# Loading the first head pair from another queue, filling the slots place by place, and another order of work in routing

**Trace summary.** How to read it: one execution, slowest core, us unless ns; L and a number is a source line. 1 busy time by engine, 2 the same in 40 slices (tenths; PEclk the granted TensorE clock), 3 DMA queues, 4 the chain that set the end, 5 groups by cost and what they waited for, 6 DMA issues and landing times. The chain is left out here.

```text
span 2322.8 us, 41823 instructions
## 1 busy us (share of the span) xinstructions
PE 2081.9 (90%) x16881; PEld 1169.8 (50%) x16881; DVE 1942.9 (84%) x3710; ACT 1324.6 (57%) x1453; POOL 551.0 (24%) x596
## 2 busy tenths in 40 slices
PE   4579997968999999999999999999999995649998
PEld 3479996533333333333333333333333334549998
DVE  5667775958999999999999999999999925747776
ACT  2333331210777777777777777777777781223332
POOL 5745554851000000000000000000000002645554
PEclk9989998975999999999999999999999997769999
DMA  7634444443000000000010000000001013524443
GB/s 251 225 78 113 122 123 123 158 150 76 6 33 23 22 34 29 15 35 32 11 38 33 9 35 33 18 27 34 25 18 36 13 42 112 173 76 103 104 113 73
DMA packets 99299, 161.01 MB, mean 69 GB/s; under 512 B 15524, under 2 KB 70116, under 8 KB 95972
## 3 DMA queue, kind: packets, MB, share of 16 engines
q1 hardware_dynamic: 78980, 124.35, 15.9%
q0 software_dynamic: 17664, 27.41, 6.0%
q10 hardware_dynamic: 2464, 6.60, 0.7%
HBM read 94.15 MB, written 67.85 MB: 70 GB/s over the span
## 5 line engine op out<-in xcount | busy, mean ns | idle before, releaser
L1391 DVE TENSOR_REDUCE mx<-pM 128x1 f32<-128x512 f32 x2032 | 1274.7, 684 | 38.0 <-PE pM L981 37.1
L1378 ACT ACTIVATE big<-pS 128x1024 f32<-128x1024 f32 x1024 | 1049.5, 1025 | 323.6 <-PE pS L1310 317.7
L1326 PE MATMUL pOv<-big,vh 128*32 128x256 f32 x8192 | 655.4, 392 | 16.0 <-ACT oe L1368 13.2
L981 PE MATMUL pM<-hk,hq 48*128 48x512 f32 x2032 | 588.4, 508 | 11.8 <-DVE mx L1391 3.4
L981 PEld LDWEIGHTS pM<-hk,hq 48*128 48x128 f32 x2032 | 237.4, 187 | 460.8 <-DVE mx L1391 439.4
L1310 PE MATMUL pS<-hq,hk 50*128 50x512 f32 x2048 | 457.8, 402 | 2.2 <-DMA hq<-mt 2.2
L1326 PEld LDWEIGHTS pOv<-big,vh 128*32 128x32 f32 x8192 | 162.2, 108 | 389.5 <-issue 208.5
L1446 POOL CAST mp<-mx 128x16 fp32r<-128x16 f32 x32 | 6.3, 197 | 1289.9 <-DVE mx L1399 1289.9
L871 ACT ACTIVATE hfe<-pHe,b1ce 128x640 f32<-128x640 f32 x128 | 102.0, 796 | 268.8 <-issue 196.2
L1310 PEld LDWEIGHTS pS<-hq,hk 50*128 50x128 f32 x2048 | 223.8, 187 | 19.7 <-issue 19.2
L596 POOL DMA_INDIRECT slots<-rowsr,destr x128 | 127.4, 996 | 50.4 <-issue 37.4
(11 more groups left out here) (160 smaller groups left out, 2697.8 us busy)
## 6 DMA issues: line engine op xcount, KB each, us to landing
W<-L_ffn_w SPq DMA_DIRECT2D x32, 1024.0 KB, 8.1
XEe<-slots SPq DMA_DIRECT2D x16, 645.0 KB, 4.2
qk_parts<-spl SPq DMA_DIRECT2D x16, 512.0 KB, 2.8
qk_parts<-W SPq DMA_DIRECT2D x16, 512.0 KB, 2.8
hq<-qk_parts SPq DMA_DIRECT2D x32, 256.0 KB
hk<-qk_parts SPq DMA_DIRECT2D x32, 256.0 KB
attn<-oe SPq DMA_DIRECT2D x64, 128.0 KB
slots<-empty ACTq DMA_DIRECT2D x8, 645.0 KB, 10.8
```

The source lines that it names most:

```text
L981: return nc.tensor.matmul(bank, q[r:r + QROWS, t * P:(t + 1) * P], k[r:r + QROWS, j * CHUNK:(j + 1) * CHUNK], start=True, stop=True)
L1326: ins = nc.tensor.matmul(pO[32 * j:32 * (j + 1), cols], vh[r // 2][:, u, e, :], pt[u % RING][:, g, e, cols], start=(u == 0 and part == 0), ...
L1378: nc.scalar.activation(pt[u % RING][:, g], pS[:, g], ACT.Exp, scale=DH ** -0.5).then_inc(exped, 1)
L1391: nc.vector.tensor_reduce(out=mx4[q][:, s:s + 1], in_=pM[:, bank[s], :], axis=AX.X, op=ALU.max).then_inc(m_reduced, 1)
```

**Starting point.**

- time, median of 3 runs: 2324.47 us (2321.58 to 2329.32)
- the profiled execution: time, span: 2324.56 us, 2322.8 us
- TensorE busy: 2081.9 us (90%)
- VectorE busy: 1942.9 us (84%)
- ScalarE busy: 1324.6 us (57%)
- GpSimd busy: 551.0 us (24%)

**Computes.**

```python
x = x + 0.5 * ffn(layernorm(x))
x = x + attn(layernorm(x))
x = x + 0.5 * ffn(layernorm(x))

def ffn(xf):                                   # 8 experts, top 2, capacity 640
    topv, topi = top_k(softmax(xf @ w_router + b_router), 2)
    pos = cumsum(onehot(e_flat))[...] - 1      # place of a token within its expert
    keep = pos < cap
    buf = zeros((8, cap, 256)).at[e_flat, pos].add(xf[tok])
    out = gelu(buf @ w1 + b1) @ w2 + b2
    y = zeros.at[tok].add(gate * out[e_flat, pos]) / sum_of_gates

def attn(x):                                   # 2 x 2048 tokens, 16 heads of 16
    q, k, v = rope and split of x @ w_qkv + b_qkv
    return softmax(q @ k.T / 4) @ v @ w_proj + b_proj
```

**Modification.** Three things. In qkv the eight transfers that read back the first pair are issued by ScalarE, four at a time, between its copies, in place of SyncE. In route(0) the slots are filled from SyncE's queue by place (each of five transfers fills 128 places of all eight experts) in place of ScalarE's queue by expert, and a scatter waits for its own place; the spare rows and the bias transpose come later. In both routing stages the engines' order of work within a chunk is another.

```diff
+            def fill(sp, j):
+                if j == 0:
+                    sp.wait_ge(empty_made, 1)
+                places = slots[0:SLOTS, :].rearrange("(e j p) d -> j p e d", e=NE, p=P)
+                sp.dma_start(places[j], empty[:, j:j + 1, :].to_broadcast([P, NE, ROW])).then_inc(filled[j], 16)
+
+            def fill_spare(sp):
+                for m in range(2):
+                    sp.dma_start(resid[m][N:N + CAP, :].rearrange("(p j) d -> p j d", p=P), empty[:, :, 0:D]).then_inc(spare_ready, 16)
...
             def tensor(pe):
-                pe.wait_ge(consts, 1)
-                pe.wait_ge(first_loaded, 48)
                 nc.tensor.transpose(start.bank, b1_nat[:], ident[0:NE * KF, 0:NE * KF]).then_inc(b1_turned, 1)
...
             def scalar(act):
-                act.wait_ge(empty_made, 1)
-                for e in range(NE):
-                    act.dma_start(slots[e * CAP:(e + 1) * CAP, :].rearrange("(p j) d -> p j d", p=P), empty[:]).then_inc(slots_ready, 16)
-                for m in range(2):
-                    act.dma_start(resid[m][N:N + CAP, :].rearrange("(p j) d -> p j d", p=P), empty[:, :, 0:D]).then_inc(spare_ready, 16)
...
                         load(0, 0, 0)
+                        start.sync(sp)
                         load(1, 1, 0)
-                        start.sync(sp)
-                        with sp.Fori(1, NCH // 2) as i:
+                        start.fill(sp, 0)
+                        load(2, 0, 1)
+                        for j in (1, 2, 3):
+                            start.fill(sp, j)
+                        load(3, 1, 1)
+                        start.fill(sp, 4)
+                        for i in range(2, NCH // 2):
                             for q in range(2):
                                 load(2 * i + q, q, i)
+                        start.fill_spare(sp)
                         tables.sync(sp)
...
                     def head():                              # TensorE
...
                         else:
-                            start.tensor(pe)
+                            pe.wait_ge(consts, 1)
                         norm_turn(pe, nb, 0, 0)
+                        if not project:
+                            pe.wait_ge(start.first_loaded, 48)
                         score(0, 0)
+                        if not project:
+                            start.tensor(pe)
...
                             if project and not last:
-                                attend(c + 2, q)
+                                attend(c + 2, q, 0)
+                            prefix(c, q)
+                            if project and not last:
+                                attend(c + 2, q, 1)
                             if not (last and q):
                                 norm_turn(pe, nb, c + 1, 1 - q)
-                            prefix(c, q)
-                            if not (last and q):
                                 score(c + 1, 1 - q)
...
                             c = 2 * i + q                    # ScalarE
-                            if not (last and q):
-                                evacuate(c + 1, 1 - q)
                             act.wait_ge(less_made, c + 1)
...
+                            if not (last and q):
+                                evacuate(c + 1, 1 - q)
...
                     def head():
+                        evacuate(0, 0)
                         if not project:
                             start.scalar(act)
-                        evacuate(0, 0)
...
+                            if m == 0 and k == 0 and c * CT + j < SLOT_TILES:     # GpSimd
+                                pool.wait_ge(filled[c * CT + j], 16)
...
+                            scatter(2 * i + q, q, 0)
                             if not last:
                                 norm_rstd(pool, nb, 2 * i + q + 2, q)
-                            scatter(2 * i + q, q)
+                            scatter(2 * i + q, q, 1)
...
                         norm_stats(nb, steps, 1, 1)          # VectorE
+                        if project:
+                            divide(2, 0, 1)
...
-                            if project and not last:
-                                divide(c + 2, q, i + 1)
+                            choose(c, q)
                             if not (last and q):
                                 normalise(c + 1, 1 - q)
-                            choose(c, q)
+                            place(c, q, i)
                             if not last:
                                 residual(c + 2, q, i + 1)
                                 norm_stats(nb, steps, c + 2, q)
-                            place(c, q, i)
...
+                            if project and c + 3 < NCH:
+                                divide(c + 3, 1 - q, (c + 3) // 2)
...
-                    half = NCH // 2 // B                     # qkv, SyncE
-                    for i in range(half):
-                        store(i, 0, ITEMS)
-
-                    store(half, 0, RING)
-                    for r in range(RING):
-                        sp.wait_ge(stored[r], 16 * (ITEMS // RING) * half)
-                    sp.wait_ge(ones_set, 1)
-                    load_parts(sp, 0, hq0, hk0, hd_loaded[0])
-                    store(half, RING, ITEMS)
-                    for i in range(half + 1, NCH // 2):
+                    for i in range(NCH // 2):
                         store(i, 0, ITEMS)
...
+                    def load_first(e):                       # qkv, ScalarE
+                        if e == 0:
+                            for r in range(RING):
+                                act.wait_ge(stored[r], 16 * (ITEMS // RING) * first)
+                            act.wait_ge(ones_set, 1)
+                        load_parts(act, 0, hq0, hk0, hd_loaded[0], (e,))
...
                             high(n, k % RING, 2 * i + k // RING)
+                            if i == first and k in (FT, FT + 2):
+                                load_first((k - FT) // 2)
```

More of the change, by code:

```diff
@@ L162, in build @@
         w_loaded = pair("w_loaded")
-        slots_ready = sem("slots_ready")
+        filled = [sem(f"filled{j}") for j in range(SLOT_TILES)]
+        meta_ready = sem("meta_ready")
         spare_ready = sem("spare_ready")
@@ L230, in scalar @@
             def scalar(act):
-                act.wait_ge(empty_made, 1)
-                for e in range(NE):
-                    act.dma_start(slots[e * CAP:(e + 1) * CAP, :].rearrange("(p j) d -> p j d", p=P), empty[:]).then_inc(slots_ready, 16)
-                for m in range(2):
-                    act.dma_start(resid[m][N:N + CAP, :].rearrange("(p j) d -> p j d", p=P), empty[:, :, 0:D]).then_inc(spare_ready, 16)
                 act.wait_ge(b1_turned, 1)
                 nc.scalar.activation(b1T[:], start.bank, ACT.Copy).then_inc(b1_out, 1)
-            start.sync, start.gpsimd, start.tensor, start.scalar = sync, gpsimd, tensor, scalar
+            start.sync, start.fill, start.fill_spare = sync, fill, fill_spare
+            start.gpsimd, start.tensor, start.scalar = gpsimd, tensor, scalar
             return start
@@ L509, in _, with attend @@
                 def _(pe):
-                    def attend(c, q):
+                    def attend(c, q, g):
                         pe.wait_ge(o_made, c + 1)
                         wait(pe, x_ready, c)
-                        for j in range(CT):
+                        for j in (2 * g, 2 * g + 1):
                             for k in range(KD):
@@ L541, in head @@
                         if project:
-                            attend(0, 0)
-                            attend(1, 1)
-                        else:
+                            for c in range(2):
+                                for g in range(2):
+                                    attend(c, c, g)
+                        else:
+                            pe.wait_ge(consts, 1)
+                        norm_turn(pe, nb, 0, 0)
+                        if not project:
+                            pe.wait_ge(start.first_loaded, 48)
+                        score(0, 0)
+                        if not project:
                             start.tensor(pe)
-                        norm_turn(pe, nb, 0, 0)
-                        score(0, 0)
                     def body(i, last):
@@ L590, in _, with scatter @@
                 def _(pool):
[L591 to L598, removed]
+                    def scatter(c, q, k):
+                        if k == 0:
+                            pool.wait_ge(routed, c + 1)
+                            hold(pool, row_copied, c + 1, passed[1])
+                        for j in range(CT):
+                            if m == 0 and k == 0 and c * CT + j < SLOT_TILES:
+                                pool.wait_ge(filled[c * CT + j], 16)
+                            nc.gpsimd.indirect_dma_start(
+                                out=slots, out_offset=bass.IndirectOffsetOnAxis(ap=dest[q][:, k, j:j + 1], axis=0),
```

(20 more changed lines are left out.)

**Effect.** Run time went down by 0.5%.

| | before | with the change |
|---|---|---|
| median | 2325.5 us (20 runs, 2319.63 to 2341.1) | 2314.97 us (20 runs, 2309.2 to 2321.96) |
| the profiled execution: time, span | 2324.56 us, 2322.8 us | 2317.33 us, 2315.5 us |
| TensorE, VectorE, ScalarE, GpSimd busy | 2081.9, 1942.9, 1324.6, 551.0 us | 2092.8, 1943.4, 1325.1, 552.2 us |

The ratio is 0.995, with a 95% interval of 0.9938 to 0.9961: 9 to 14 us faster. The prediction was 2298 us, 2286 to 2311.

The account below looks back on a forecast made before the run. Three stages of one serial program, each bounded by something else: ScalarE's stall on a store, the start of GpSimd's scatters, SyncE's load-and-store round. 14 + 7 + 5 = 26 us off 2324.5 gives 2298 us, 8 in 10 between 2286 and 2311.

Parts of the forecast that it names:

- 14 of 18 us back in qkv: Attention's preparation: ScalarE's 22.54 us stop behind the first pair's loads mostly goes; two pauses of some 2.6 us stay.
- 7 us in the first routing stage: Route(0): GpSimd issues scatters without a gap, so only their start can move, from 30.73 to near 22; 7 us expected.
- the first scatter could come near 22 us: Route(0): with the logits' work put first, the first scatter, issued at 30.73 before, could come near 22.
- the fills by place would gate it: Route(0), first scatter: about 5.7 MB go before the fourth fill lands, 14 us at 400 GB/s, longer in smaller packets.
- 5 us in the second routing stage: Route(1): prefix and place before the residual bring each scatter forward some 4 us, once; SyncE's round stays; 5 us expected.

**Why the prediction was wrong.**

The forecast was a gain of 26 us: 14 in attention's preparation (qkv), 7 in the first routing stage, 5 in the second. The medians gained 10.5 us. By the profiles of all kernels that had a part, against those that had not, the three parts brought 5.7 (137.1 to 131.4 us), 3.2 (391.6 to 388.4, with the stage behind it) and 5.2 (141.1 to 135.9): 14 us. The direction, the places and the size of the third term were right; the first two terms were mis-sized, and that took the time out of the range. The main cause is in qkv: the eight loads, though on another queue, still held up the stores, because their shape keeps only a few of the 16 transfer engines busy; with the same bytes as transfers of 128 rows qkv took 116.7 us in place of 131.4.

**The step that failed most: 14 of 18 us back in qkv.** The prediction said that the first pair's loads, once on ScalarE's queue, would no longer stand ahead of the stores, and would cost little by sharing the transfer engines. It saw the sharing and left 4 of 18 us for it; 12 stayed lost. Another queue took away the order of issue, not the place where the packets meet. ScalarE waited 22.5 us for stores with the change and 23.6 us before; only the part that now falls into idle time was won. With the loads cut to 16 columns, and the same eight issues by ScalarE, qkv took 116.9 us against 130.0 with the change; with all 1.5 MB as transfers of 128 rows in place of 16 and 32, it took 116.7. So 13 us are lost neither to issuing nor to the amount, but to the loads' shape. Alone, loads of 16 and 32 rows of 8 KB moved 47 to 62 GB/s with one to two tenths of the 16 engines' time busy, and but for 0.1 us never more than four of their rows were under way. A store leaves sixteen small packets, read as one for each engine. Around the loads twelve or thirteen of them came together and the rest up to several us later, and the store was not complete before the last: 6.2 and 12.3 us to landing in place of 2.7. How much of that the 8 KB packets add to the few engines was not taken apart.

The Trainium skill's page "DMA: Bandwidth & Descriptors" says in its section "Why a DMA increments its semaphore by 16 and not by 1" that a transfer from SyncE's or ScalarE's queue uses the largest number of engines, up to 16, that divides the slowest dimension of both of its sides, and takes the lowest-numbered ones. The loads' DRAM side begins with a dimension of 4 (256 KB each) or 2 (128 KB each), so by that rule four loads run on four engines and four on two, and the trace agrees: the eight loads had 24 small packets, the eight transfers of 128 rows 128. Which engines they were, no row shows. If both sorts take the lowest-numbered ones, an estimate by that rule, two engines carry 1.05 MB of the 1.57; at the trace's 51 GB/s for the pair that is 20.5 us. The trace has a duration of that size or a little more, as the stores have shares there too: in the kernel before, the store issued behind all eight loads released ScalarE 26 us after the first load's issue (471.56 to 497.97). The same page's section "Issuing engines are not separate DMA queues" says that transfers of all queues interleave on the same 16 engines, and the four waits of 5 us that were left with the loads on the other queue agree with it.

**Second: 7 us in the first routing stage.** The prediction held that the first scatter could come near 22 us, that the fills by place would gate it, and that the gain at the start would stay to the stage's end. The fills did not gate it: it was issued 1.0 us after VectorE's last work on its rows (23.81 to 24.82), as before (29.72 to 30.73). But it came at 24.82, 5.9 us sooner and not 8.7. The logits were there at 16.76, after eight transposes of 1.94 us in all and a score of 3.56 (1.97 and 3.58 before), and the scatter follows the logits by 8.1 us. Then a new end took over. The scatters finished 5 us sooner, the rotary tables did not, since VectorE still began them at 103.8 us (103.4 before); their last copy at 117.4 now ends the stage, and 3.95 us were left. Another 0.7 went in the next stage: its first up-projection matmuls took 0.47 us each, at a granted clock of 0.50 (the lower level, 1.2 GHz), for 5.5 us in place of 2.5, before they fell to 0.31. That the off-path tables would become the path was not weighed at all.

**Third: 5 us in the second routing stage was right**, and so was its reason: prefix and place ahead of the residual bring the scatters forward once. SyncE's round of loads and a store stayed at 12.8 to 14.8 us (13.7 to 14.7 before) and the divide still waited for it, while the first scatter came 37.0 us after attention's end in place of 41.4 (means of the profiles). These 4.4 us are the term; the rest of the 5.2 is within the 3 us by which the stage differs between profiles of one kernel.

**What is between 14 us by stages and 10.5 us by medians.** Single runs of both kernels spread over more than 10 us, the longer ones at a lower mean granted clock: the change from 2309 us at 0.954 to 2322 at 0.948 in the first series, and in a second series the change from 2307.6 at 0.955 to 2323.3 at 0.947 and the kernel before from 2322.2 at 0.951 to 2336.8 at 0.945. The medians were 10.5 us apart in the first series and 15.8 in the second. So the clock inside attention can account for the rest. That it falls equally often in both kernels was not shown: of the five profiles with the new order in routing four had such a stretch, of the three with the old order none.

**What to carry to other kernels.**

Moving a transfer to another queue frees whatever was issued behind it, not what shares its transfer engines. Look at how many engines its shape keeps busy: a long tail at some 50 GB/s with two or three engines busy was the sign here. A load that must run beside others is better given many rows first (128 here, against 16 and 32) and another queue second. When the work that ends a stage is brought forward, look up what ends next (here tables that ended 3 us ahead of the scatters): the gain stops there.

**What the hardware showed beside.**

Eight loads of 1.57 MB in 16 and 32 rows were on their way for 27 us and held up the stores meanwhile (6.2 and 12.3 us to landing); the same bytes in 128 rows left the stores at 3 us and cost qkv nothing.

TensorE's granted clock fell to its lower level, 1.2 GHz, inside the attention stage in four of eight profiles, each time some 1,250 to 1,260 us after it had risen, with TensorE busy 98% of the time until then; in the other four it stayed at 2.4 GHz for the 1,335 to 1,338 us to the stage's end. Attention took 1351 to 1355 us in the four and 1342 to 1345 in the others. The stretch was 17 to 20.5 us long in three of them; in the fourth it was 7 us, and the lower level at the beginning of attention lasted 89 us where it was 61 to 75 in the others. All four had the new order in routing, but a fifth profile with it had no such stretch. What brings it on stays open.
